# A twelve-stage decoder on eight cores: softmax weights normalized before their transposes, fewer elementwise steps around quantization and factor heads, and a new order of work

## The chip, the cores and the metric

The kernel runs on the 8 cores of one Trainium2 chip. Each core takes 4 of the 32 samples, holds a copy of every weight it needs and talks to no other core. The metric is the device time of the slowest core in microseconds (us). Engines are named as in the profile: PE is the matrix engine TensorE (PEld its weight loads), DVE is VectorE, ACT is ScalarE, POOL is GpSimd, SP is SyncE, whose queue issues the DMAs.

## The reference

`x` is (32, 128, 128): per sample 128 tokens of 128 channels; the context is (32, 77, 128). Four layers of three stages; after each stage `x = layernorm(x + stage(x))`. The stages are named l0a, l0x, l0f, ... l3f (self-attention, cross-attention, feed-forward of layers 0 to 3). Those that the change touches inside:

```
l1a  h = ln(x)*g+b; q,k,v = h @ ternary(qkv_w).T        # 16 heads x 64
     ternary(w) = clip(round(w/s), -1, 1)*s,  s = mean|w| of each row of w
     weights = softmax(q.k/8 inside a band of 32 tokens);  out = (weights @ v) @ ternary(out_w).T
l1x  xn = ln(x)*g+b; out = softmax((xn wq).(ctx wk)/8) @ (ctx wv) @ w_out + b_out; out*tanh(gate)   # 16 x 64
l1f  bitlinear(ln(gelu(bitlinear(ln(x))))), l3f  bitlinear(silu(bitlinear(x))*bitlinear(x))
     bitlinear(x) = (round(x*127/max|x|)*max|x|/127) @ (one scale per matrix, -1/0/1 entries).T + b
l3x  two times  y = ln(y + heads(y)): 8 heads x 16, Q,K,V by small matrices, Q masked the first time (d <= s),
     A = softmax_d(K/2).T V;  heads = softmax_d(Q/2) A, @ Wo.T;  then y = ln(y + E2 D2 silu(E1 D1 y))
```

The other stages are a quantized single-head attention (l0a), masked and biased cross-attentions of 16 heads of 8 (l0x, l2x), routed experts (l0f, l2f), a kernelized attention (l2a) and a causal linear attention (l3a).

## The kernel before, in words

Everything of a core stays in SBUF: `x` as (128 tokens, 4 samples, 128), the weights of a stage, and scratch buffers whose place is shared between stages. Each stage is a Python class or function that hands, for each engine, generator programs: l0a, l0x, l0f, l1a, l1x, l2a, l2x, l2f and l3a one for each of two lanes (`l1a0` does samples 0 and 2, `l1a1` samples 1 and 3), l1f, l3x and l3f one for each sample. The table `ORDER` is a long list of words per engine; `core.run` reads it, and each word advances one program up to its next `yield`. So the table alone sets the order of the instructions on each engine; semaphores make the data right. The last step of each stage program is a drain of its engine; when all engines have drained a stage, SP clears that stage's semaphores and only then issues the weight loads of a stage two or three further on. Where a stage's last word stands in the table therefore also sets when later weights are asked for.

Programs that belong to no stage: `constants` (casts of small rows, `split_rows`, L2463 to L2475) and `ternary` (L1509 to L1636), which turns l1a's weights `w_l1a_qkv` (24 blocks 128x128) and `w_l1a_out` into ternary form in the background of layer 0: row sums of |w| on DVE, reciprocal, multiply-and-round to integers on top of a large constant (`ROUND`; adding it rounds a float, subtracting it leaves the integer), a clip, then on ACT a Relu that completes the clip (L1620, L1621) and 25 multiplications by the row's scale (L1627), 32 PE transposes (L1611) and 8 evictions (L1633).

Wide attention (L1008 to L1490) serves l1a, l1x and l3a. For a sample of l1a or l1x: projections, scores per chunk of heads (four chunks of 4 heads in l1a, three of 6, 6 and 4 in l1x), row maximum on DVE (L1406), exp on ACT per head (L1311), PE transposes of the unnormalized weights (L1183), ACT evictions, products with V (L1193). Meanwhile DVE sums all 16 heads in one instruction (L1414) and takes reciprocals; POOL spreads them to full tiles (L1100); PE turns those tiles (L1205), ACT evicts them (L1329), and DVE multiplies the product in PSUM by them (L1422).

`TokenQuant` (L1688 to L1710) quantizes activations of l1f and l3f: maximum, scale, multiply plus `ROUND`, then `integers` (L1710) subtracts `ROUND` into bf16, which PE transposes and ACT copies. `FactorHeads` and `factor_transformer` (L1968 to L2250) are l3x: softmaxes over 16 channels of q and k as two separate chains on DVE (L2044 to L2069), a mask added on DVE (L2046), and after each half `y + update` on DVE (L2212), whose result the layer norm reads.

At the start SP issues every load (L2425), in the order small constants, `x`, l0a, l0x, ternary.

## Time and profile before

| | us |
|---|---|
| device time, median of 3 runs | 508.14 (506.05 to 523.12) |
| device time of the profiled execution | 507.73 |
| its span, core 7 (the slowest) | 506.0 |
| spans of the other cores | 500.3 to 504.1 |
| busy, core 7: PE / DVE / ACT / POOL | 401.3 / 348.9 / 240.6 / 111.4 |
| mean granted TensorE clock, cores | 0.863 to 0.900 |

The span is the time from the first to the last instruction of one core; what lies around it is 507.73 - 506.0 = 1.7 us. A busy share is an average over twelve stages with different limits, so it is read per stretch. The stretches used below are, roughly: start-up and the head of l0a (0 to 15), l0a and the first half of l0x (15 to 51), the rest of l0x (51 to 78), l0f (78 to 112), l1a and l1x (112 to 237), l1f and l2a (237 to 282), l2x, l2f and l3a (282 to 424), l3x (424 to 474), l3f and the end (474 to 506). Neighbouring stages overlap by some us. The column PEclk is the TensorE clock that was granted, as a share of full speed.

### The profile page before, as it was taken

How to read it: one execution, taken by the hardware profiler on the slowest of the kernel's cores; microseconds unless marked ns; L12 is line 12 of the kernel's file. 1: busy time of each engine (PE TensorE's matmuls, PEld its weight loads, DVE VectorE, ACT ScalarE, POOL GpSimd, SP SyncE). 2: the span in 40 equal slices, each digit the busy share in tenths (PEclk: the TensorE clock that was granted, in tenths of full speed). 3: DMA queues.
4: the chain of work that ended last, by engine and by line, in shares of the span. 5: the costliest groups of instructions: out<-in, count | busy, mean ns of one | idle time of the engine just before them, and what ended most of it. 6: DMA issues, size and time to landing. Idle time of an engine off the chain costs nothing.

```text
span 506.0 us, 8473 instructions; the slowest of 8 cores (500.3 to 506.0 us)
## 1 busy us (share of the span) xinstructions
PE 401.3 (79%) x2920; PEld 318.9 (63%) x2920; DVE 348.9 (69%) x1060; ACT 240.6 (48%) x665; POOL 111.4 (22%) x151
## 2 busy tenths in 40 slices
PE   3358867979999999996466787899999998767443
PEld 2236446867777787885355554699888997645212
DVE  3899843774666736489885668454666566899897
ACT  2219996437656658485151659563221213224231
POOL 4134210111741304042334413100020000101301
PEclk9998965899999999999855799699999999899755
DMA  7703000004000020000160051040002000000000
GB/s 166 244 4 92 1 0 1 1 3 168 0 1 1 1 80 1 0 2 2 34 209 0 1 194 58 0 168 1 1 31 68 1 1 2 1 0 2 0 1 21
DMA packets 10128, 19.75 MB, mean 39 GB/s; under 512 B 2502, under 2 KB 6534, under 8 KB 9574
## 3 DMA queue, kind: packets, MB, share of 16 engines
q1 hardware_dynamic: 10086, 19.22, 12.0%
q8 instruction: 23, 0.38, 0.3%
q14 instruction: 19, 0.16, 0.1%
HBM read 18.95 MB, written 0.26 MB: 38 GB/s over the span
## 4 chain that ended last, share of the span: by engine, by line
PE 53%; DVE 19%; ACT 12%; issue 9%; DMA 2%; POOL 2%; SPq 2%; POOLq 1%; DVEq 0%; ACTq 0%
PE bank L861 5%; PE bank L1126 4%; PE bank L849 4%; PE bank L850 4%; PE bank L1136 4%; PE bank L1238 4%; PE bank L1146 4%; ACT l2x_e L700 3%; PE bank L1167 3%; PE bank L1218 3%; PE bank L610 2%; ACT w_l1a_qkv L1627 2%; PE bank L1156 2%; PE bank L597 1%; ACT l0x_e L700 1%
## 5 line engine op out<-in xcount | busy, mean ns | idle before, releaser
L894 ACT ACTIVATE l2f_sg<-bank 128x256 f32<-128x256 f32 x32 | 11.8, 384 | 26.9 <-PE bank L850 26.9
L943 DVE TENSOR_TENSOR l2f_h<-l2f_sg,bank 128x256 f32<-128x256 f32 x32 | 12.9, 418 | 15.7 <-ACT l2f_sg L894 15.5
L849 PE MATMUL bank<-l2f_xT,l2f_w_l2f_w 128*128 128x256 f32 x64 | 20.4, 402 | 0.0
L850 PE MATMUL bank<-l2f_xT,l2f_w_l2f_w 128*128 128x256 f32 x64 | 20.0, 395 | 0.0
L1311 ACT ACTIVATE l1a_e<-bank,l1a_top 128x128 f32<-128x128 f32 x64 | 17.2, 409 | 4.8 <-DVE l1a_top L1406 4.8
L861 PEld LDWEIGHTS bank<-l2f_w_l2f_w,l2f_h 128*128 128x128 f32 x128 | 18.1, 196 | 1.7 <-DVE l2f_h L943 0.6
L861 PE MATMUL bank<-l2f_w_l2f_w,l2f_h 128*128 128x128 f32 x128 | 18.7, 280 | 0.3 <-DVE l2f_h L943 0.3
L700 ACT ACTIVATE l0x_e<-bank,l0x_top 128x77 f32<-128x77 f32 x64 | 14.9, 383 | 4.7 <-DVE l0x_top L737 4.6
L700 ACT ACTIVATE l2x_e<-l2x_e,l2x_top 128x77 f32<-128x77 f32 x64 | 16.6, 354 | 0.2 <-DVE l2x_top L737 0.2
L1406 DVE TENSOR_REDUCE l1a_top<-bank 128x4 f32<-128x512 f32 x16 | 10.4, 685 | 8.1 <-PE bank L1172 8.0
L1311 ACT ACTIVATE l1x_e<-bank,l1x_top 128x77 f32<-128x77 f32 x64 | 14.9, 358 | 2.2 <-DVE l1x_top L1406 2.2
L1408 DVE TENSOR_TENSOR l3a_w<-bank,w_const 128x512 f32<-128x512 f32 x16 | 10.0, 682 | 8.5 <-PE bank L1167 8.5
L527 POOL TENSOR_TENSOR l0x_kspread<-l0x_kT,w_const 128x1232 f32<-128x1232 f32 x4 | 9.6, 2399 | 27.3 <-ACT l0x_kT L679 27.3
L1218 PEld LDWEIGHTS bank<-l3a_v,l3a_w 128*128 128x128 f32 x128 | 14.7, 192 | 0.8 <-issue 0.8
L1218 PE MATMUL bank<-l3a_v,l3a_w 128*128 128x65 f32 x128 | 14.8, 274 | 0.1
L597 PE MATMUL bank<-l0x_kspread,l0x_q 128*128 128x462 f32 (+1 forms) x24 | 12.4, 605 | 2.4 <-DVE l0x_q L755 2.3
L1676 POOL TENSOR_TENSOR l1f_n_rstd<-l1f_n_ve,w_const 128x1 f32<-128x1 f32 x12 | 8.4, 696 | 26.5 <-DVE l1f_n_ve L1660 26.5
L610 PE MATMUL bank<-w_ident,l2x_e 128*77 128x128 f32 x64 | 11.4, 343 | 3.4 <-ACT l2x_e L700 3.1
L1676 POOL TENSOR_TENSOR l3a_n_rstd<-l3a_n_ve,w_const 128x1 f32<-128x1 f32 x4 | 2.2, 560 | 53.6 <-DVE l3a_n_ve L1660 53.6
L850 PEld LDWEIGHTS bank<-l2f_xT,l2f_w_l2f_w 128*128 128x128 f32 x64 | 12.7, 199 | 1.9
L1676 POOL TENSOR_TENSOR l3x_n_rstd<-l3x_n_ve,w_const 128x1 f32<-128x1 f32 x12 | 6.6, 553 | 32.0 <-DVE l3x_n_ve L1660 31.8
L1414 DVE TENSOR_REDUCE l1a_sums<-l1a_e 128x16 f32<-128x2048 f32 x4 | 9.1, 2285 | 5.8 <-ACT l1a_e L1311 5.8
(530 smaller groups left out, 1263.8 us busy)
## 6 DMA issues: line engine op xcount, KB each, us to landing
l2x_fb<-in_fside SPq DMA_DIRECT2D x4, 616.0 KB, 9.0
l2f_w_l2f_w<-in_l2f_w SPq DMA_DIRECT2D x1, 2048.0 KB, 10.0
w_l1a_qkv<-in_l1a_qkv SPq DMA_DIRECT2D x1, 1536.0 KB, 9.9
l1x_w_l1x_wkv<-in_l1x_wkv SPq DMA_DIRECT2D x1, 1024.0 KB, 7.6
l2f_w_l2f_w<-in_l2f_w SPq DMA_DIRECT2D x1, 1024.0 KB, 12.0
l1f_w_l1f_wide<-in_l1f_wide SPq DMA_DIRECT2D x1, 960.0 KB, 5.2
w_l1a_out<-in_l1a_out SPq DMA_DIRECT2D x1, 512.0 KB, 11.4
w_l1f_w<-in_l1f_w SPq DMA_DIRECT2D x2, 256.0 KB, 10.9
```

The costliest lines, as they stand in the source:

```text
L597: last = pe.matmul(out, q[:, p, :], kspread[:, p, h0:h1, :], start=True, stop=not masked)
L610: last = pe.transpose(bank[p][c][0:S2, j * T:(j + 1) * T], e[:, p, 4 * j + c, :], core.ident)
L700: last = act.activation(e[:, p, h, :], src, ACT.Exp, bias=top[:, p, h:h + 1])
L849: pe.matmul(pg(c, p)[0:m, :], wg, res.xT[:, p, :], start=True, stop=True)
L850: pe.matmul(pu(c, p)[0:m, :], wu, res.xT[:, p, :], start=True, stop=True).then_inc(hidden_done[p], 1)
L861: last = pe.matmul(ybank(y, p)[:, b * D:(b + 1) * D], h[:, p, c % buffers, b * T:(b + 1) * T], w, start=(k == 0 and b == 0), stop=(k == le ...
L1126: last = pe.matmul(bank[p][Q[half]][:, (c % 4) * T:(c % 4 + 1) * T], wq[:, c * 128:(c + 1) * 128], xT[:, p, :], start=True, stop=True)
L1136: last = pe.matmul(bank[p][KB[half]][:, (c % 4) * K:(c % 4 + 1) * K], wk[:, c * 128:(c + 1) * 128], src, start=True, stop=True)
L1146: pe.matmul(bank[p][V[half]][0:K, :], src, wv[:, half * 512:(half + 1) * 512], start=True, stop=True).then_inc(v_done, 1)
L1218: last = pe.matmul(bank[p][OB[c]][:, (h - h0) * (HD + 1):(h - h0 + 1) * (HD + 1)], w[:, p, place[h], :], v[:, p, h, :], start=True, stop=True)
L1238: last = pe.matmul(bank[p][Y][:, 0:D], (oT[:, p] if soft else oT)[:, c, :], wo[:, c, :], start=(c == 0), stop=(c == 7 and not bias_row))
L1311: last = act.activation(e[:, p, h, :], scores_in(p, c)[:, h - h0, :], ACT.Exp, bias=top[:, p, h:h + 1])
```

## The change

1. **Wide softmaxes.** In l1a and l1x DVE now sums, inverts and multiplies `e` chunk by chunk (`normalize_weights`) before PE transposes it. The POOL spread, the eight PE transposes of it per sample, their ACT evictions and the multiplication on DVE go; ACT copies the product with V straight from PSUM into `oT`.
2. **Ternary weights.** Relu and the 25 scalings on ACT go. DVE clips on both sides; q's and k's row scales are folded into `score_scale`, used by l1a's q eviction (now eight 128x128 instead of two 128x512 per sample); v's scales go into the rows of `w_out` in its evictions (eight 128x128 instead of two 128x512); `-ROUND` is a bias in the six evictions of `w_qkv`.
3. **TokenQuant.** `integers` goes; PE transposes the f32 values that still carry `ROUND`, and ACT takes it off as a bias. Two one-column multiplications per sample of l1f and of l3f move from DVE to POOL.
4. **l3x.** q and k share one chain over 256 columns; the mask is added by a bf16 matmul; the three residuals are added by identity matmuls in PSUM, which the norms read; the last norm adds `x + b` prepared on POOL.
5. **Start-up.** ACT issues seven of the first loads; only one of the bias rows is in the first group, the rest follow later; `split_rows` yields between its steps.
6. **Order.** The whole table `ORDER` is new, drains included.

```diff
-        l0a0 l0a1 l0a0 l0x0 l0a1 l0x1 l0a0 l0a1 l0a0*3 l0a1 l0x0 l0a1*2 l0x0 l0x1 l0x0 l0x1 l0x0*2 l0x1*2
+        l0a0*2 l0a1 l0x0 l0a0 l0a1*2 l0a0*2 l0x1 l0a1 l0x0 l0a1 l0x0 l0a0 l0x1 l0x0*3 l0x1 l0x0*2 l0x1 l0x0*2
...
-                pool.wait_ge(inverted, count(t))
-                for k in range(2):
-                    pairs, of = whole[:, p, 4 * k:4 * k + 4, :], rinv[:, p, 8 * k:8 * k + 8]
-                    last = pool.tensor_copy(pairs.rearrange("p f (a d) -> p (f a) d" if cross else "p f (a d) -> p a f d", a=2),
...
             for c in range(4):
-                pe.wait_ge(exped, count(t, NC, max(chunk_of(4 * c + 3), EB[c])))
+                pe.wait_ge(e_ready, count(t, NC, chunk_of(4 * c + 3)))
+                pe.wait_ge(exped, count(t, NC, EB[c]))
...
-                        for at in range(4):
-                            last = pe.transpose(bank[p][RT[k]][:, at * T:(at + 1) * T], whole[:, p, 4 * k + at, :], core.ident)
...
+                        for c in range(4 * half, 4 * half + 4):
+                            last = act.activation(whole[:, p, c, :], bank[p][Q[half]][:, (c % 4) * T:(c % 4 + 1) * T],
+                                                  ACT.Copy, scale=core.score_scale[:, c:c + 1])
...
-                dve.tensor_tensor(heads, bank[p][PV[half]][:, :], heads, ALU.mult).then_inc(oT_ready, 1)
+        def normalize_weights(t):
+            for c, (h0, h1) in enumerate(CHUNKS):
+                if c:
+                    yield
+                dve.wait_ge(exped, count(t, NC, c))
+                dve.tensor_reduce(sums[:, p, h0:h1], e[:, p, h0:h1, :], AX.X, ALU.add).then_inc(summed, 1)
+                dve.wait_ge(summed, count(t, NC, c))
+                dve.reciprocal(rinv[:, p, h0:h1], sums[:, p, h0:h1]).then_inc(inverted, 1)
+                yield
+                dve.wait_ge(inverted, count(t, NC, c))
+                dve.tensor_tensor(e[:, p, h0:h1, :], e[:, p, h0:h1, :],
+                                  rinv[:, p, h0:h1].unsqueeze(2).to_broadcast([P, h1 - h0, K]), ALU.mult).then_inc(e_ready, 1)
...
-        dve.tensor_scalar(w_qkv[:, :, :], w_qkv[:, :, :], ROUND + 1, -ROUND, ALU.min, ALU.add)
-        dve.tensor_scalar(w_out[:, :], w_out[:, :], ROUND + 1, -ROUND, ALU.min, ALU.add).then_inc(step, 1)
+        dve.tensor_scalar(w_out[:, :], w_out[:, :], ROUND + 1, ROUND - 1, ALU.min, ALU.max).then_inc(clipped, 1)
+        dve.tensor_scalar(w_qkv[:, :, :], w_qkv[:, :, :], ROUND + 1, ROUND - 1, ALU.min, ALU.max)
+        dve.wait_ge(clipped, 1)
+        dve.tensor_scalar(w_out[:, :], w_out[:, :], -ROUND, row_scale[:, nb:nb + 1], ALU.add, ALU.mult).then_inc(step, 1)
...
-        act.activation(w_qkv[:, :, :], w_qkv[:, :, :], ACT.Relu, bias=core.ones_sq[:, 0:1])
...
-            last = act.activation(w, w, ACT.Identity, scale=row_scale[:, j:j + 1], bias=row_less[:, j:j + 1])
...
-        dve.tensor_scalar(self.q[:, t], self.t[:, t], -ROUND, None, ALU.add).then_inc(self.ready, 1)
...
+        pool.wait_ge(q1.back_ready, n)
+        pool.tensor_scalar(f1[:, t, :], q1.back[:, t, :], mean[:, 0:1], None, ALU.mult).then_inc(f1_ready, 1)
...
-        pe.transpose(bank[t][:, :].bitcast(BF16)[:, 0:T], q1.q[:, t, 0, :], core.identb[:, :]).then_inc(a_turned, 1)
+        pe.transpose(bank[t][:, 0:T], q1.t[:, t, 0, :], core.ident).then_inc(a_turned, 1)
...
+                pe.matmul(self.by_head(self.area(t, k)), self.core.identb[:, :],
+                          self.core.diagb[:, :].unsqueeze(1).to_broadcast([P, self.H, self.E]), start=False, stop=True)
...
+        pe.matmul(self.area(t, 0), self.core.ident, before, start=True, stop=False)
...
-            dve.tensor_tensor(s[:, t], area(t, 0).unsqueeze(1), before, ALU.add).then_inc(y_summed[k], 1)
...
+            for tile, dram, group in beside:
+                act.dma_start(tile, dram).then_inc(core.loaded[group][0], 16)
```

Three places of the new order; before first, then the change. ACT, second half of l0x (L1627 and L1620 are the ternary preparation, the others l0x: L700/L704 exp, L708/L712 evictions, L715/L719 and L720/L724 the output side):

```order
L700 ACTIVATE l0x_e<-bank,l0x_top 128x77 x4
L1627 ACTIVATE w_l1a_qkv<-w_l1a_qkv,row_less,row_scale 128x128 x6
L720 ACTIVATE l0x_y<-bank 128x128
L708 ACTIVATE l0x_eT<-bank 77x512 x2
L1627 ACTIVATE w_l1a_qkv<-w_l1a_qkv,row_less,row_scale 128x128 x6
L708 ACTIVATE l0x_eT<-bank 77x512 x2
L1627 ACTIVATE w_l1a_qkv<-w_l1a_qkv,row_less,row_scale 128x128 x6
L715 ACTIVATE l0x_rT<-bank 128x128
L1627 ACTIVATE w_l1a_out<-w_l1a_out,row_less,row_scale 128x1024
L720 ACTIVATE l0x_y<-bank 128x128
```

```order
L704 ACTIVATE l0x_e<-bank,l0x_top 128x77 x16
L724 ACTIVATE l0x_y<-bank 128x128
L712 ACTIVATE l0x_eT<-bank 77x512 x3
L704 ACTIVATE l0x_e<-bank,l0x_top 128x77 x16
L712 ACTIVATE l0x_eT<-bank 77x512 x3
L719 ACTIVATE l0x_rT<-bank 128x128
L712 ACTIVATE l0x_eT<-bank 77x512
L724 ACTIVATE l0x_y<-bank 128x128
L712 ACTIVATE l0x_eT<-bank 77x512
L719 ACTIVATE l0x_rT<-bank 128x128
L724 ACTIVATE l0x_y<-bank 128x128
L320 ACTIVATE l0f_xT<-bank 128x256
```

The ternary words are gone from this place; the six evictions of `w_qkv` (now L1606) and the eight of `w_out` follow in l0f.

PE, first samples of l1a (L1167/L1159 scores, L1172/L1164 band mask, L1183/L1176 transposes of `e`, L1193/L1186 products with V, L1205 transposes of the spread reciprocals, L1238/L1215 output projection):

```order
L1146 MATMUL bank<-w_l1a_qkv,l1a_xT 128x512 x2
L1183 MATMUL bank<-w_ident,l1a_e 128x128 x12
L1193 MATMUL bank<-l1a_w,l1a_v 64x128 x8
L1205 MATMUL bank<-w_ident,l1a_qT 128x128 x8
L1167 MATMUL bank<-l1a_kT,l1a_qT 128x128 x8
L1172 MATMUL bank<-bandb,identb 128x512 x2
L1167 MATMUL bank<-l1a_kT,l1a_qT 128x128 x8
L1172 MATMUL bank<-bandb,identb 128x512 x2
L1193 MATMUL bank<-l1a_w,l1a_v 64x128 x8
L1183 MATMUL bank<-w_ident,l1a_e 128x128 x12
```

```order
L1128 MATMUL bank<-l1a_xT,w_l1a_qkv 128x128 x8
L1176 MATMUL bank<-w_ident,l1a_e 128x128 x4
L1138 MATMUL bank<-w_l1a_qkv,l1a_xT 128x512 x2
L1176 MATMUL bank<-w_ident,l1a_e 128x128 x8
L1159 MATMUL bank<-l1a_kT,l1a_qT 128x128 x8
L1164 MATMUL bank<-bandb,identb 128x512 x2
L1159 MATMUL bank<-l1a_kT,l1a_qT 128x128 x8
L1164 MATMUL bank<-bandb,identb 128x512 x2
L1176 MATMUL bank<-w_ident,l1a_e 128x128 x4
L1186 MATMUL bank<-l1a_w,l1a_v 64x128 x16
L1108 MATMUL bank<-w_ident,l1a_xn 128x128
L1215 MATMUL bank<-w_l1a_out,l1a_oT 128x128 x8
```

The transposes of the reciprocals are gone; those of `e` now stand in more pieces, with other work between them.

DVE, start of l3x, before the low part of sample 1 and the normalization of sample 0, now both samples (L2044/L2026 row maxima, L2046 mask, L2052, L2055/L2028 subtraction, L2065 to L2069/L2036 to L2040 normalization):

```order
L2044 TENSOR_REDUCE l3x_top<-bank 128x8
L2046 TENSOR_TENSOR l3x_q<-bank,w_const 128x128
L2050 TENSOR_REDUCE l3x_top<-l3x_q 128x8
L2052 TENSOR_TENSOR l3x_k<-bank,l3x_top 128x128
L2055 TENSOR_TENSOR l3x_q<-l3x_q,l3x_top 128x128
L2065 TENSOR_REDUCE l3x_tot<-l3x_k 128x8
L2067 RECIPROCAL l3x_tot<-l3x_tot 128x8
L2069 TENSOR_TENSOR l3x_k<-l3x_k,l3x_tot 128x128
L2065 TENSOR_REDUCE l3x_tot<-l3x_q 128x8
L2067 RECIPROCAL l3x_tot<-l3x_tot 128x8
L2069 TENSOR_TENSOR l3x_q<-l3x_q,l3x_tot 128x128
```

```order
L2026 TENSOR_REDUCE l3x_top<-bank 128x16
L2028 TENSOR_TENSOR l3x_qk<-bank,l3x_top 128x256
L2026 TENSOR_REDUCE l3x_top<-bank 128x16
L2028 TENSOR_TENSOR l3x_qk<-bank,l3x_top 128x256
L2036 TENSOR_REDUCE l3x_tot<-l3x_qk 128x16
L2038 RECIPROCAL l3x_tot<-l3x_tot 128x16
L2040 TENSOR_TENSOR l3x_qk<-l3x_qk,l3x_tot 128x256
L2036 TENSOR_REDUCE l3x_tot<-l3x_qk 128x16
L2038 RECIPROCAL l3x_tot<-l3x_tot 128x16
L2040 TENSOR_TENSOR l3x_qk<-l3x_qk,l3x_tot 128x256
```

The five rows before L2065 and the six behind it, for one sample, are now two and three, each over 256 columns.

## Rows read from the trace of the kernel before

**Rows 1.** Windows, core 7: stretch, its us, busy us of PE, PEld, DVE, ACT, POOL, PEclk, DMA share, GB/s.

```profile
0.00:15.00 15.00, 5.45 (x17) 4.06 (x18) 6.27 (x22) 2.99 (x6) 5.59 (x12) 1.00 0.78 184
15.00:51.00 36.00, 22.69 (x141) 14.63 (x139) 32.68 (x85) 16.64 (x59) 12.15 (x9) 0.95 0.31 101
51.00:78.00 27.00, 18.90 (x150) 12.38 (x146) 16.77 (x42) 26.39 (x76) 4.38 (x9) 0.82 0.00 1
78.00:112.00 34.00, 29.91 (x159) 25.02 (x159) 21.85 (x94) 16.02 (x29) 3.83 (x6) 0.79 0.00 1
112.00:237.00 125.00, 117.79 (x1032) 96.75 (x1030) 78.69 (x174) 83.37 (x235) 39.91 (x51) 1.00 0.07 26
237.00:282.00 45.00, 28.10 (x168) 21.79 (x169) 33.56 (x114) 14.09 (x30) 17.84 (x22) 0.66 0.22 68
...
424.00:474.00 50.00, 36.39 (x220) 28.32 (x219) 44.95 (x184) 16.98 (x60) 6.68 (x13) 0.97 0.00 1
474.00:506.00 32.00, 10.26 (x48) 4.46 (x46) 26.11 (x101) 6.53 (x13) 5.06 (x9) 0.50 0.03 8
```

**Rows 2.** ScalarE groups, 15 to 112 us: busy us, mean ns, idle before and releaser.

```profile
L1627 ACT ACTIVATE w_l1a_qkv<-w_l1a_qkv,row_less,row_scale 128x128 f32<-128x128 f32 x24 | 9.9, 560 | 0.0
...
L1633 ACT ACTIVATE w_l1a_qkv<-bank 128x512 f32<-128x512 f32 x6 | 3.4, 596 | 3.3 <-PE bank L1611 3.3
...
L1620 ACT ACTIVATE w_l1a_qkv<-w_l1a_qkv,ones_sq 128x3072 f32<-128x3072 f32 x1 | 2.9, 2859 | 1.0 <-DVE w_l1a_out L1556 1.0
```

**Rows 3.** Timeline, 0 to 16 us: start, duration, instruction, idle time before and its releaser.

```profile
3.52 0.43 SPq L2425 DMA_DIRECT2D w_rows<-in_rows  x1
...
9.34 0.23 DVE L2456 CAST ident<-w_ident 128x128 f16<-128x128 f32 x1 [7.44 <-DMA w_rows<-in_rows]
...
11.41 0.40 PE L2397 MATMUL bank<-bias_parts,pick 96*128 96x256 bf16 x1 [2.12 <-DVE bias_parts L2473]
...
13.96 0.68 PE L584 MATMUL bank<-w_cT,l0x_w_l0x_wk 128*128 128x77 f32 x2 [2.15 <-DMA l0x_w_l0x_wp<-in_l0x_wp]
```

**Rows 4.** Timeline, 45 to 56 us: a GpSimd instruction and two of VectorE.

```profile
46.85 1.75 DVE L1555 TENSOR_SCALAR w_l1a_qkv<-w_l1a_qkv 128x3072 f32<-128x3072 f32 x1
...
47.90 2.82 POOL L527 TENSOR_TENSOR l0x_kspread<-l0x_kT,w_const 128x1232 f32<-128x1232 f32 x1 [2.08 <-ACT l0x_kT L679]
...
48.52 2.74 DVE L1556 TENSOR_SCALAR w_l1a_out<-w_l1a_out 128x1024 f32<-128x1024 f32 x1
```

**Rows 5.** TensorE groups, 112 to 243 us.

```profile
L1205 PE MATMUL bank<-w_ident,l1x_qT 128*128 128x128 f32 x32 | 5.1, 280 | 3.5 <-ACT l1x_oT L1329 2.9 <-POOL l1x_qT L1100 0.6
```

**Rows 6.** VectorE groups, 112 to 243 us.

```profile
L1414 DVE TENSOR_REDUCE l1a_sums<-l1a_e 128x16 f32<-128x2048 f32 x4 | 9.1, 2285 | 5.8 <-ACT l1a_e L1311 5.8
...
L1422 DVE TENSOR_TENSOR l1a_oT<-bank,l1a_oT 128x512 f32<-128x512 f32 x8 | 5.2, 674 | 0.2 <-ACT l1a_oT L1329 0.2
```

**Rows 7.** GpSimd groups, 112 to 243 us.

```profile
L1100 POOL COPY l1x_qT<-l1x_rinv 128x512 f32<-128x512 f32 x8 | 4.7, 612 | 10.9 <-DVE l1x_rinv L1416 10.9
```

**Rows 8.** Chain of waits, over the span: start, duration, link.

```profile
160.49 0.87 PE bank L1183 x8
...
249.88 2.98 DMA l2a_w_l2a_wo<-in_l2a_wo
```

**Rows 9.** VectorE groups, 424 to 506 us.

```profile
L2067 DVE RECIPROCAL l3x_tot<-l3x_tot 128x8 f32<-128x8 f32 (+1 forms) x16 | 3.2, 202 | 0.5
...
L1710 DVE TENSOR_SCALAR l3f_q_q<-l3f_q_t 128x128 bf16<-128x128 f32 (+1 forms) x8 | 2.6, 327 | 0.3
L2069 DVE TENSOR_TENSOR l3x_q<-l3x_q,l3x_tot 128x128 f32<-128x128 f32 x8 | 2.3, 292 | 0.3
...
L2212 DVE TENSOR_TENSOR l3x_s<-bank,l3x_y 128x128 f32<-128x128 f32 x8 | 2.3, 286 | 0.9 <-PE bank L2175 0.6 <-PE bank L2017 0.2
```

**Rows 10.** VectorE groups, 237 to 282 us.

```profile
L1942 DVE TENSOR_REDUCE l2a_top<-bank 128x32 f32<-128x256 f32 x4 | 1.5, 418 | 0.0
```

**Rows 11.** GpSimd groups, 424 to 506 us.

```profile
L1676 POOL TENSOR_TENSOR l3f_n_rstd<-l3f_n_ve,w_const 128x1 f32<-128x1 f32 x4 | 2.3, 573 | 15.5 <-DVE l3f_n_ve L1660 15.5
```

## The prediction on record

> **What bounds the kernel now.** I read the windows first, cut where stages end [rows 1]. They show which engine fills each stretch, and that no engine fills all. DVE is busy 32.7 of 36 us from 15 to 51, ACT 26.4 of 27 from 51 to 78, PE 29.9 of 34 (at a granted clock of 0.79) from 78 to 112 and 117.8 of 125 from 112 to 237, DVE again 33.6 of 45 in l1f and l2a, 45.0 of 50 in l3x and 26.1 of 32 in l3f. So a saving counts where its engine is that of the stretch, and DVE and ACT savings in l1a and l1x count little. Then I read the groups of those engines for the instructions that the change removes, the timeline for the start and for one overlap, and the chain of waits for the pitch of a transpose and for a late weight load.
>
> The sum is made against the profiled execution, 507.7 us; the median of the runs, 508.1, is 0.4 above it, so the forecast stands for either. From one run to the next this kernel can tell about 2% (10 us) from no change; "same" below means 498 to 518.
>
> **A. Start to the end of l0x (0 to 78 us).** Start: VectorE waits until 9.34 for the bias rows, issued at 3.52, before it casts the identity; PE's bias matmul comes at 11.41, and at 13.96 PE still waits for an l0x weight [rows 3]. With one row in the first group and two queues issuing, I take 1 us; nothing if the transfers and not their issue are the limit (DMA share 0.78 [rows 1]), 3 at most. From 15 to 51, DVE loses five reductions that move into l0f and keeps the rest: I take 3. From 51 to 78, ACT loses L1620 (2.9) and the 24 scalings of L1627 (9.9) [rows 2], and their two smaller fellows for `w_out`: with those about 15 of its 26.4 busy us. The next are PE (18.9) and DVE (16.8) [rows 1], so the stretch can fall from 27 to 19, which is 8. The six wide evictions of `w_qkv` (0.60 each [rows 2]) stay and move behind. **Sum -12; ends -4 (DVE, already 91% busy before, holds both halves back) and -18 (DVE's 49.5 us of 15 to 78 packed with hardly a gap).**
>
> **B. l0f (78 to 112).** PE had 29.9 us of work at clock 0.79, following a stretch in which ACT starved it (0.82) [rows 1]. At full clock the same work would take 29.9 x 0.79 = 23.6. Against this, ACT now does 14 ternary evictions there, and DVE five reductions, at 16.0 and 21.9 busy of 34. I take 40% of the 6.3: **-2.5; ends 0 and -7.**
>
> **C. l1a and l1x (112 to 237).** PE is the bound. It loses 64 transposes (32 in l1x [rows 5], by the same code as many in l1a). A transpose costs PE 0.87 / 8 = 0.109 us in a full row of them [rows 8], so 7.0; the waits ahead of those in l1x were 3.5 [rows 5]. Gain at most 10.5. New is a wait: the transposes of `e` no longer follow the exp but a sum, a reciprocal and a multiplication on DVE. Neither instruction exists yet in this shape; a chunk of 4 heads is a quarter of L1414, 2.285 / 4 = 0.57, the multiplication of 512 columns is like L1422, 0.67 [rows 6], the reciprocal like L2067, 0.20 [rows 9]: 1.45 us per chunk, for 4 chunks in l1a and 3 in l1x of each sample, 28 in all. Two lanes share PE, and the other lane's scores, projections and products cover one such chain at a time. If one chunk per sample is exposed, 8 x 1.45 = 11.6 eats the gain. DVE's work grows by about 4 x 1.45 - (2.285 + 0.20 + 2 x 0.67) = 2.0 per l1a sample and less in l1x, to some 91 of 118 us; ACT's by the narrower q evictions, 8 x 0.41 (9.9 / 24 [rows 2]) less 2 x 0.60, 2.1 per l1a sample, to 92: neither is the bound. POOL's eight copies per stage (0.61 each [rows 7]) and the wait for them are gone from the path. **-7; ends -10.5 and +2.**
>
> **D. l1f and l2a (237 to 282).** DVE loses eight `integers` at about 0.33 and eight one-column multiplications at about 0.20 (rates of L1710 and L2067 [rows 9]), 4.2 in all. PE, at clock 0.66, works in f32 instead of bf16 for the transposes. POOL makes the factor in about 0.57, the price of its other one-column work [rows 11], beside a transpose, an eviction and a matmul: hidden; without that cover 8 x 0.57 = 4.6. **-2; ends 0 and -4.2.**
>
> **E. l3x (424 to 474).** DVE is 90% busy. Per sample it had 17 wide operations and 4 reciprocals for the softmaxes of both halves: 17 x 0.29 (L2069, also bound to the reductions) + 4 x 0.20 = 5.7 [rows 9]. Now it has 8 operations over 256 columns, 0.42 each as the one of that width [rows 10], and 2 reciprocals: 3.75. Four additions at 0.286 [rows 9] go to PE and POOL, 1.1. Together 3.1 per sample, 12.3 in all. PE gets 16 matmuls more, 1.7 us at the pitch of a transpose and 4.5 at full latency, on top of 36.4; so PE is next at 38 to 41 of the new 40. I take **-9.5; ends -4 and -12.3.**
>
> **F. l3f and the end (474 to 506).** The same 4.2 leaves DVE (busy 26.1 of 32, the clock at 0.50); what stays is a chain over DVE, PE and ACT. **-3; ends -1 and -4.2.**
>
> **G. Order.** Drains stand later in the new table (on DVE, l0a's after about half of l0x, l2a's in the middle of l2x), so weight loads are asked for later; one was already late, 2.98 us for l2a's output weight [rows 8]. **+1; ends 0 and +5.** l2x, l2f and l3a keep their instructions: 0.
>
> Sum: -12 - 2.5 - 7 - 2 - 9.5 - 3 + 1 = -35.0, and 507.7 - 35.0 = 472.7, so **473 us**.
>
> **Rivals.**
> *Dense packing (0.10).* Every term at its good end: -18 - 7 - 10.5 - 4.2 - 12.3 - 4.2 = -56, 451 us. For it: the order as a whole is new. Against it: DVE's total would have to be nearly gapless in layer 0 and in l3x together.
> *Normalization exposed (0.13).* Two chunks per sample wait on PE: 16 x 1.45 = 23 less 10.5 is +12.7 where C has -7, so 493 us. For it: PE already waited for its spread tiles, and DVE serves both lanes in one order. Against it: at 94% busy PE nearly always had other work.
> *The next engine takes over (0.13).* Half of A and half of E: DVE in layer 0, PE in l3x. 473 + 6 + 4.8 = 484 us.
> *Collisions of DVE and POOL (0.05).* One multiplication over 1024 columns took 2.74 us beside a POOL instruction that started 0.6 us before it, while the same over 3072 columns just ahead took 1.75 [rows 4]. At that pace 1024 columns are 0.58, so 2.16 were lost: VectorE ended 0.5 us behind POOL. The 28 new multiplications read two SBUF tensors. POOL without its copies is busy (39.9 - 9.4) / 125 = 24% of that stretch, so 7 of 28 would meet it; at a mean POOL instruction of 39.9 / 51 = 0.8 us this is 5.5 us, at 2.16 it is 15: 478 to 488, likeliest 478. The Trainium skill (SBUF — State Buffer, section "Who interferes with whom") says that a VectorE instruction with two SBUF inputs and a GpSimd instruction that reads SBUF block each other for the whole instruction; by that rule every such meeting costs, and the overlap in the trace agrees in its kind, for an instruction with one input.
> *No net gain (0.03).* All bad ends: -4 + 2 - 4 - 1 + 5 = -2, 506 us.
> *Slower (0.04).* All 28 chunks stand on PE's path: 40.6 less 10.5 is +30 in C, thus 473 + 37 = 510; and a PE that waits loses its clock, as in l1f and l2a, where it is busy 28.1 of 45 and is granted 0.66 [rows 1]. PE's 110 us at 0.85 instead of 1.00 take 19 more: 529 us. It decides once over 24 of the 28 are exposed at full clock, or about half of them with that clock. Against it: a chunk's 1.45 us is shorter than what PE has to do for the other lane.
>
> **Numbers.** The forecast's own case has 0.52. Its ends, added as independent, give about 463 to 487. The range takes in the exposed case at 493 and most of the packed one: **452 to 495**. Faster by over 2%: all but the last two, 0.93 less a little for their overlap, 0.92. Within 2%: 0.05; slower by over 2%: 0.03.
>
> **What would show it.** In the profile after: 15 to the end of l0x near 52 us with DVE over 90% busy; l0f at a clock above 0.85; l1a and l1x near 118 us, PE over 93% busy at 1.00, and the wait ahead of the transposes of `e`, released by DVE, under 5 us in all; l3x near 40 us with DVE at about 33 busy; l3f near 29. Wrong would be: long PE waits for the multiplication of `e`, a clock below 0.95 in l1a or l1x, multiplications far above 0.67 beside POOL, or a weight transfer as releaser at a stage's start.

## The result: 487.9 us, and the profile after

| | before | changed |
|---|---|---|
| device time, median | 508.81 us (4 runs) | 487.92 us (4 runs, 486.1 to 489.3) |
| ratio to before, 95% interval | 1 | 0.9605 [0.9546, 0.9663] |
| span of the profiled core | 506.0 (core 7) | 484.3 (core 1) |
| busy, profiled core: PE / DVE / ACT / POOL | 401.3 / 348.9 / 240.6 / 111.4 | 401.9 / 343.7 / 233.6 / 108.8 |

By the ratio the kernel is 20.1 us faster, 4% of its time, where 34.7 were forecast from 507.7. (Some executions fall into a slower state, with a lower granted clock on one die, like the one of 523.12 us among the four of before; ratios are of the others alone.) The windows of the changed kernel, cut at its own ends of stages (columns as in [rows 1]):

```profile
15.00:49.00 34.00, 25.04 (x161) 15.61 (x159) 31.38 (x82) 17.01 (x60) 12.01 (x10) 0.85 0.16 53
49.00:69.00 20.00, 14.82 (x127) 9.83 (x123) 14.52 (x39) 12.46 (x46) 3.36 (x7) 0.83 0.23 60
69.00:108.00 39.00, 34.74 (x197) 27.74 (x196) 26.95 (x105) 22.51 (x46) 5.06 (x8) 0.87 0.01 1
108.00:171.00 63.00, 56.09 (x517) 44.79 (x518) 45.73 (x108) 41.17 (x127) 18.08 (x18) 0.97 0.11 35
171.00:232.00 61.00, 57.22 (x478) 48.24 (x477) 44.11 (x120) 43.42 (x125) 13.65 (x19) 0.97 0.05 17
232.00:267.00 35.00, 19.29 (x83) 14.18 (x80) 24.58 (x79) 8.43 (x18) 16.17 (x22) 0.56 0.30 88
...
421.00:463.00 42.00, 34.10 (x195) 25.12 (x194) 36.86 (x134) 15.47 (x46) 9.32 (x18) 0.98 0.00 1
463.00:484.30 21.30, 11.89 (x45) 5.69 (x44) 16.82 (x58) 6.86 (x12) 5.10 (x12) 0.50 0.04 13
```

They answer to [rows 1] like this: 15 to the end of l0x took 63 us and takes 54; l0f has clock 0.87 instead of 0.79, but fills 39 us instead of 34, with ternary evictions and first work of l1a in it; l1a and l1x fill 124 us at 0.97, PE busy 113 of them. The clock of l1a and l1x was 1.00 before. The line from 421, l3a's last matmul, has no counterpart in [rows 1], where l3x is cut at 424, 8 us ahead of that matmul. For an account by stage I took from both timelines the end of the last matmul of each stage, and later the same for d_l0f, the first experiment below:

| end of | before | changed | d_l0f | gain, changed (d_l0f) | forecast |
|---|---|---|---|---|---|
| l0x | 77.9 | 69.1 | 70.0 | 8.8 (7.9) | 12 (A) |
| l1x | 244.6 | 232.0 | 226.1 | 3.8 (10.6) | 9.5 (B, C) |
| l2a | 290.4 | 280.2 | 273.5 | -2.4 (-1.6) | 2 (D) |
| l3a | 432.1 | 421.2 | 414.4 | 0.7 (0.8) | 0 |
| span | 506.0 | 484.3 | 479.8 | 10.8 (8.5) | 12.5 (E, F) |

So about 6 us were missing between l0x and l1x, 4 in l1f and l2a, 3 before and 2 at the end (G's +1 stands in no row). (The table is of the slowest core of each trace, and cores of one run differ by 2 to 6 us, so single us of it are not to be read. The medians over the eight cores of the same executions give the gains 7.4, 4.6, -2.9, 0.3 and 10.5, and for d_l0f 8.2, 10.8, -2.4, -0.2 and 8.8.)

The 0.7 of the row of l3a is a sum of larger parts. l2x takes 2.8 us more than before (33.1 to 35.9), l2f 4.8 less (50.1 to 45.3) and l3a 1.3 more, though none of their instructions changed. In l2f the granted clock was another, before first, then the change (some neighbours' matmuls lie in the window, 18 more before):

```profile
323.50:373.60 50.10, 48.88 (x285) 44.07 (x285) 28.38 (x108) 19.83 (x43) 1.40 (x3) 0.93 0.12 43
...
316.10:361.40 45.30, 44.42 (x267) 39.66 (x267) 27.28 (x106) 19.20 (x42) 1.40 (x3) 1.00 0.13 47
```

At 50.1 x 0.07 the clock is some 3.5 of the 4.8 us, by estimate. The forecast's 0 for these three stages came out because their parts nearly cancel.

**What was late.** The waits of the changed kernel from 108 to 171 us (engine, tile and line, released by; us in total, times, longest):

```profile
DVE l1a_xn L1663 <- POOL l1a_n_rstd L1657: 5.6, 1, 5.6
PE bank L1159 <- DVE l1a_v L1371: 4.2, 2, 3.8
...
PEld bank L1176 <- DVE l1a_e L1405: 0.9, 2, 0.7
...
PE bank L1176 <- DVE l1a_e L1405: 0.5, 1, 0.5
```

The two waits for the normalized weights (`l1a_e`, L1405) are small, 1.4 us in l1a; from 171 to 232 us there are 1.3 us of them in l1x. The large one is VectorE's for a norm on GpSimd, and PE's for the `v` that VectorE evicts behind it. GpSimd's timeline shows why the norm (L1657) is late:

```profile
113.97 1.15 POOL L1570 TENSOR_SCALAR w_l1f_w<-w_l1f_w 128x512 f32<-128x512 f32 x1 [0.22 <-issue]
130.15 0.61 POOL L1570 TENSOR_SCALAR w_l1f_w<-w_l1f_w 128x512 f32<-128x512 f32 x1 [15.03 <-SPq L2413]
130.80 2.16 POOL L1084 MEMSET l1x_kT<- 128x2464 f32 x1
...
136.35 1.80 POOL L1086 MEMSET l1x_v<- 96x2048 f32 x1
138.13 0.55 POOL L1657 TENSOR_TENSOR l1a_n_rstd<-l1a_n_ve,w_const 128x1 f32<-128x1 f32 x1
```

GpSimd stood still for 15.03 us until SP cleared a stage, then worked off one ternary step and three fills of l1x's buffers, 8.0 us together, and only then the norm. The chain of waits shows what SP had waited for (start, duration, link):

```profile
129.78 0.06 DVEq L270
...
129.92 0.08 SPq L2413
...
130.80 2.16 POOL l1x_kT L1084
...
138.15 0.53 POOL l1a_n_rstd L1657
...
138.78 0.35 DVE l1a_xn L1663
...
140.47 1.95 PE bank L1159 x16
```

VectorE's step at 129.78 (L270) is its drain of l0f. l0f's last arithmetic on VectorE ended at 111.3; in the old table the drain stood right behind it, and SP's clearing was done by 115.5. In the new table it stands 22 and 26 steps later, among those of l1a.

A second late drain stands before l2a:

```profile
235.93 0.43 DVEq L270
...
241.60 0.43 POOLq L270
...
242.17 0.33 SPq L2417
...
243.49 2.62 DMA l2a_w_l2a_wo<-in_l2a_wo
...
246.20 0.67 PE bank L315 x2
```

VectorE drained one part of l1x at 235.93, GpSimd the last at 241.60; only then came l2a's weights, and PE at 246.20. Before the change SP asked for them right at l1x's end [rows 8].

### The profile page after: what moved, and what is told of

It reads as the page before. It is cut to its first block, busy times and chain, and to the rows that moved or that the text cites. A ratio compares the mean times of both kernels' runs of the same rounds, so it can differ in the third digit from the quotient of the medians.

```text
span 484.3 us, 8369 instructions; the slowest of 8 cores (481.8 to 484.3 us)
## 1 busy us (share of the span) xinstructions
PE 401.9 (83%) x2884; PEld 315.3 (65%) x2884; DVE 343.7 (71%) x1023; ACT 233.6 (48%) x660; POOL 108.8 (22%) x155
## 4 chain that ended last, share of the span: by engine, by line
PE 55%; DVE 18%; ACT 11%; issue 7%; POOL 4%; DMA 2%; POOLq 1%; SPq 1%; DVEq 1%; ACTq 1%
PE bank L865 4%; PE bank L1138 4%; PE bank L1118 4%; PE bank L1128 4%; PE bank L853 4%; PE bank L1215 4%; PE bank L1159 4%; PE bank L854 3%; PE bank L1198 3%; PE bank L614 3%; PE bank L1186 2%; ACT l2x_e L704 2%; PE bank L601 2%; ACT l0x_e L704 1%; PE bank L631 1%
## 5 line engine op out<-in xcount | busy, mean ns | idle before, releaser
L898 ACT ACTIVATE l2f_sg<-bank 128x256 f32<-128x256 f32 x32 | 11.4, 383 | 24.9 <-PE bank L854 24.8
L853 PE MATMUL bank<-l2f_xT,l2f_w_l2f_w 128*128 128x256 f32 x64 | 19.3, 383 | 0.1
L854 PE MATMUL bank<-l2f_xT,l2f_w_l2f_w 128*128 128x256 f32 x64 | 19.0, 379 | 0.0
L704 ACT ACTIVATE l2x_e<-l2x_e,l2x_top 128x77 f32<-128x77 f32 x64 | 16.8, 351 | 0.2 <-DVE l2x_top L741 0.2
L704 ACT ACTIVATE l0x_e<-bank,l0x_top 128x77 f32<-128x77 f32 x64 | 14.3, 350 | 2.8 <-DVE l0x_top L741 2.8
L614 PE MATMUL bank<-w_ident,l2x_e 128*77 128x128 f32 x64 | 11.4, 340 | 3.6 <-ACT l2x_e L704 3.6
L1286 ACT ACTIVATE l3a_v<-bank 128x512 f32<-128x512 f32 x8 | 4.7, 598 | 19.9 <-PE bank L1138 19.9
L1159 PE MATMUL bank<-l1a_kT,l1a_qT 64*128 64x128 f32 x128 | 10.4, 307 | 4.2 <-DVE l1a_v L1371 4.2
L531 POOL TENSOR_TENSOR l2x_kspread<-l2x_kT,w_const 128x1232 f32<-128x1232 f32 x4 | 9.0, 2257 | 21.5 <-ACT l2x_kT L683 21.5
L614 PE MATMUL bank<-w_ident,l0x_e 128*77 128x128 f32 x64 | 10.6, 315 | 3.8 <-ACT l0x_e L704 3.7
L1159 PEld LDWEIGHTS bank<-l1a_kT,l1a_qT 64*128 64x128 f32 x128 | 8.9, 209 | 7.1 <-issue 7.1
L1657 POOL TENSOR_TENSOR l1x_n_rstd<-l1x_n_ve,w_const 128x1 f32<-128x1 f32 x8 | 4.9, 606 | 38.7 <-DVE l1x_n_ve L1641 38.6
## 6 DMA issues: line engine op xcount, KB each, us to landing
w_l1a_qkv<-in_l1a_qkv SPq DMA_DIRECT2D x1, 1536.0 KB, 10.6
w_l1a_out<-in_l1a_out SPq DMA_DIRECT2D x1, 512.0 KB, 12.5
w_l1f_w<-in_l1f_w SPq DMA_DIRECT2D x2, 256.0 KB, 10.8
```

The lines of the kernel that those rows point to most:

```text
L614: last = pe.transpose(bank[p][c][0:S2, j * T:(j + 1) * T], e[:, p, 4 * j + c, :], core.ident)
L704: last = act.activation(e[:, p, h, :], src, ACT.Exp, bias=top[:, p, h:h + 1])
L853: pe.matmul(pg(c, p)[0:m, :], wg, res.xT[:, p, :], start=True, stop=True)
L854: pe.matmul(pu(c, p)[0:m, :], wu, res.xT[:, p, :], start=True, stop=True).then_inc(hidden_done[p], 1)
L1159: last[a] = pe.matmul(bank[p][2 * half + a][:, at * K:(at + 1) * K], whole[rows, p, f, :], padded[rows, p, f, :], start=(at == 0), stop=(k ...
```

## The experiments

Ratios are to before on the same chip, with their 95% intervals; one hundredth is 5.1 us. All edits are to the changed kernel. The drains first.

**d_l0f.** VectorE's drains of l0f moved (words of its row of the table; the last word of a name is the drain):

```diff
-        l0f0 l1a0*2 l0f1 l1a1*2 l0f1*3 l1a0 l0f1*2 l1a0*2 l0f1 l1a0*8 l0f0 l1a0*2 l1a1 l1a0*2 l1a1*6 l1a0 l1a1*6 l0f1 l1a1
+        l0f0*2 l1a0*2 l0f1 l1a1*2 l0f1*3 l1a0 l0f1*2 l1a0*2 l0f1*2 l1a0*10 l1a1 l1a0*2 l1a1*6 l1a0 l1a1*7
```

> Only the order table is edited: VectorE's last step of l0f (its drain) moves 22 and 26 steps forward, right behind l0f's last arithmetic step on that engine. Theory 'late drains': in the changed kernel SP clears l0f at 129.9 us because VectorE drains it at 129.8, in the middle of l1a; GpSimd then fills l1x's buffers for 7.4 us, and l1a's norm stands behind that fill, so VectorE waits 5.6 us and the matrix engine 4 to 7. With the drain at about 112 us the fill is done before the norm is due: 3 to 6 us faster than the changed kernel, about 483. Rival 'normalization': l1a lost its gain to the sum, reciprocal and multiplication ahead of the transposes; then this edit gives under 1 us, about 488.

Measured: 482.29 us, ratio 0.9509 [0.9465, 0.9552]; in the same job d_l1x has 486.61 and nowait 486.50, so the edit is worth 4 to 5 us. GpSimd's fills and the norm behind them in its timeline:

```profile
114.93 1.84 POOL L1571 TENSOR_SCALAR w_l1f_w<-w_l1f_w 128x512 f32<-128x512 f32 x2 [0.22 <-SPq L2414]
116.81 2.15 POOL L1085 MEMSET l1x_kT<- 128x2464 f32 x1
...
122.35 1.81 POOL L1087 MEMSET l1x_v<- 96x2048 f32 x1
125.76 0.60 POOL L1658 TENSOR_TENSOR l1a_n_rstd<-l1a_n_ve,w_const 128x1 f32<-128x1 f32 x1 [1.60 <-DVE l1a_n_ve L1642]
```

The fill ran from 116.8 to 124.2 and the norm at 125.8, 12.4 us sooner than before the edit. The theory of the late drains holds for l0f. Part of what the stall cost was clock: l1a, at 0.97 for 63.0 us in the changed kernel, is

```profile
108.30:165.60 57.30, 53.97 (x515) 43.54 (x515) 46.25 (x109) 41.08 (x126) 18.17 (x18) 1.00 0.10 38
```

here, with PE busy 54.0 us instead of 56.1.

**d_l1x and d_both.** The same for l1x: d_l1x moves GpSimd's two drains (first pair of lines); d_both has d_l0f's edit, this one and the second pair, VectorE's drains of l1x.

```diff
-        l1x0 l1f1 l1f2 l1x0 l1f0 l1f1 l1x1 l1f2 l1f3 l1f2 l1f3 l1x1
+        l1x0*2 l1f1 l1f2 l1f0 l1f1 l1x1*2 l1f2 l1f3 l1f2 l1f3
...
-        l1x0 l1f2 l1f1 l1f0 l1x1 l1f2*3 l1x1 l1f1 l1x0 l1f3 l1f2 l1f1 l1f3 l1f1 l1x1
+        l1x0*2 l1f2 l1f1 l1f0 l1x1 l1f2*3 l1x1*2 l1f1 l1f3 l1f2 l1f1 l1f3 l1f1
```

> Only the order table is edited: GpSimd's last step of l1x (its drain) moves 2 and 4 steps forward, ahead of steps of l1f that wait for their norms. Theory 'late drains': SP asked for l2a's weights at 242.2 us because GpSimd's drain of l1x came at 241.6, while VectorE had drained it by 236.4. The weights come about 5 us earlier and l2a with them: 3 to 5 us faster than the changed kernel, about 484. Rival: l1f's own chain on VectorE sets the end of this stretch whenever l2a starts; then under 1 us, 487 to 488.

> Only the order table is edited: the two drains of l0f on VectorE as in d_l0f, and those of l1x on VectorE (9 and 6 steps forward) and on GpSimd (2 and 4). In d_l1x, where GpSimd alone was moved, SP still asked for l2a's weights at 241.5 us, right behind a drain of VectorE at 240.9. Theory 'late drains': now the weights are asked for at about 5 us behind l1x's end less, and l2a starts earlier: 2 to 5 us below d_l0f (482.3), 477 to 480. Rival 'l1f sets it': in d_l1x the x that l2a needs was written by l1f at 245.8 us, as late as the weights came; then within 1 us of d_l0f.

Measured: d_l1x 486.61, 0.9607 [0.9537, 0.9676]; d_both 484.13, 0.9496 [0.9475, 0.9516]. In d_both SP asks for l2a's weights 1.0 us behind VectorE's last instruction of l1x (230.1), where it was 5.8 us in the changed kernel,

```profile
231.10 0.33 SPq L2418 DMA_DIRECT2D l2a_w_l2a_wq<-in_l2a_wq  x1
```

and yet l2a does not start 5 us behind l1x's end, as the chain of waits shows:

```profile
234.96 0.55 POOL l1f_n_rstd L1658
...
235.79 2.21 issue
238.00 0.65 POOLq L271
...
238.68 0.36 DVE w_x L1664
...
239.17 0.68 PE bank L316 x2
```

Between the norm that GpSimd does for l1f at 234.96 and the write of `x` on VectorE at 238.68 (L1664) there is a gap of 2.21 us and a drain; PE turns `x` for l2a at 239.17. The rival holds: l1f's own chain was as late as the weights. The second late drain stood on the chain and cost next to nothing: d_l1x is at the changed kernel's ratio, and d_both at d_l0f's within the intervals.

**pool_order.** Is the queue on GpSimd the whole of the 5 us? The drains stay late, only the fill goes behind the norms.

```diff
-        ternary l1x1 ternary l1x0 l1a1 l1a0 ternary*2
+        ternary*2 l1a1 l1a0 l1x1 l1x0 ternary*2
```

> Only GpSimd's order is edited: the first steps of l1x (which wait for SP's clearing of l0f and then fill l1x's buffers) stand behind the two norms of l1a that stood behind them. The drains stay late. Theory 'the norm was queued behind the fill': the wait of VectorE for l1a's norm goes (5.6 us) although SP clears l0f at 130 us as before; gain close to d_l0f's, 4 to 6 us, 482 to 484. Rival 'the late weights of l1x or the late start of its fill cost it': then less than half of d_l0f's gain comes, 486 to 488.

Measured: 487.76 us, 0.9626 [0.9609, 0.9643]: no gain, though the norm is on time. Its timeline (all engines, 126 to 147 us) has two other things in the way:

```profile
126.56 0.60 POOL L1658 TENSOR_TENSOR l1a_n_rstd<-l1a_n_ve,w_const 128x1 f32<-128x1 f32 x1 [9.20 <-DVE l1a_n_ve L1642]
...
131.66 0.20 ACT L1333 ACTIVATE l1x_tanh_gate<-w_cols 128x1 f32<-128x1 f32 x1 [2.40 <-SPq L2414]
...
141.13 3.51 POOL L1086 MEMSET l1x_w<- 96x4096 f32 x1
...
142.55 3.92 DVE L1664 TENSOR_SCALAR w_x<-l1a_r,l1a_n_mv,l1a_n_rstd 128x128 f32<-128x128 f32 x1
...
144.58 1.80 POOL L1087 MEMSET l1x_v<- 96x2048 f32 x1
```

ScalarE too has a first step of l1x in the middle of l1a (`tanh_gate`) and waits 2.40 us for the clearing. And the fill, now at 139 to 146, meets VectorE's write of `x` (L1664), which usually takes 0.34 us: it starts at 142.55 and ends at 146.47, when the last fill (144.58 + 1.80 = 146.38) is done. Both stand on the trace's chain of waits (`tanh_gate` at 131.66 behind SP's clearing, and 3.81 us of L1664 from 142.63), and the clock of l1a is 0.97 again. My account of the loss was too narrow: a late clearing holds each engine whose first step of the next stage stands early, and here the fill cost as much where it met an instruction of VectorE on the path. That these two make up the whole 5 us is not shown, as neither was moved by itself. The Trainium skill says this of such a meeting (SBUF — State Buffer, section "Who interferes with whom"): a VectorE instruction in a mode with two ports and a GpSimd one exclude each other for the whole instruction. The 3.6 us here fit this, though no view shows the mode that L1664 ran in.

**d_all2.** On every engine each drain up to l3a's right behind the last step before it, drains in the order of the stages. (That order matters: SP counts an engine's drains, of whichever stage they are. In d_all, where l2a's drains stood ahead of the last of l1f's, SP could clear `l1f_y_done` ahead of an increment by PE, so there is no time for it.) A piece of PE's row:

```diff
-        l1x1 l1f0 l1x1 l1f0 l1f2 l1x1 l1f2 l1f1*2 l1f3*2 l2a0*2 l1f2 l1f0 l2a0 l1f2 l2a0*2 l2x0 l2a0 l1f3 l2x0 l1f1 l1f3 l2x0
+        l1x1 l1f0 l1x1*2 l1f0*2 l1f2*2 l1f1*3 l1f3*2 l2a0*2 l1f2 l2a0 l1f2*2 l2a0*2 l2x0 l2a0 l1f3 l2x0 l1f3
```

> Only the order table is edited: on all engines the drain of every stage up to l3a stands right behind that stage's last arithmetic step on that engine, stages in their order. Of some 25 clearings only l0f's was late enough to hold anything (5.6 us); if an early drain is free this is like d_both, 0.95 of before, 481 to 484. Rival 'drains are dear on the path': each early drain makes its engine wait until its last write has landed, 0.1 to 0.4 us, some 40 of them on the matrix engine and VectorE, a third on the path: 4 to 6 us more than d_both, 486 to 490.

Measured: 482.56 us, 0.9512 [0.9491, 0.9534], with d_both at 0.9496 and d_l0f at 0.9509. Moving all the others buys nothing, and costs nothing that is measured, with intervals of about 1 us to each side (2 for d_l0f). Of the new table's drains only those of l0f on VectorE mattered.

**nowait and nowait_d.** What the normalization ahead of the transposes costs: the same instructions, but the products go aside and PE takes the weights as they come from exp (unnormalized attention in l1a and l1x). nowait is this edit of the changed kernel, nowait_d the same of d_both.

```diff
-                pe.wait_ge(e_ready, count(t, NC, chunk_of(4 * c + 3)))
-                pe.wait_ge(exped, count(t, NC, EB[c]))
+                pe.wait_ge(exped, count(t, NC, max(chunk_of(4 * c + 3), EB[c])))
...
-                dve.tensor_tensor(e[:, p, h0:h1, :], e[:, p, h0:h1, :],
+                dve.tensor_tensor(aside[:, p, 0:h1 - h0, :], e[:, p, h0:h1, :],
```

> Leaves out the use of the normalized weights in l1a and l1x: VectorE does the same sums, reciprocals and multiplications, but writes the products to a buffer aside, and the matrix engine transposes the weights as they come from exp, as soon as they are there. All instructions stay, only the wait of the transposes for VectorE goes (the kernel computes unnormalized attention in these two stages). Theory 'normalization exposed' (two chunks a sample): 10 to 20 us faster than the changed kernel, below 478. Theory 'hidden, the loss is the drains': the trace shows 0.9 us and 1.3 us of such waits in the two stages, so 0 to 3 us faster, 485 to 488.

> d_both with the edit of nowait: the products of the normalization go aside in l1a and l1x and the matrix engine transposes the weights straight from exp, so that only its wait for VectorE is gone (the kernel computes unnormalized attention in these two stages). In nowait the stall behind l0f's late drain may have covered such waits; here it is gone. Theory 'hidden': within 2 us of d_both, ratio 0.946 to 0.952. Rival 'exposed once the stall is gone': 4 us or more below d_both, ratio under 0.942.

Measured: nowait 486.50, 0.9587 [0.9541, 0.9633], no difference that shows against 0.9605; nowait_d 480.80, 0.9428 [0.9399, 0.9457], 3.5 us below d_both (by their intervals 1 to 6). It falls between the two expectations. In the two traces l1x ends at 225.7 (d_both) and 224.9 (nowait_d), so some 1 us of it is seen where the waits are (1.1 by the medians over the cores). Most of the rest appears in l2x and l2f, which the edit doesn't touch: 35.9 us at a granted clock of 0.86 against 34.7 at 0.89, and 47.9 at 0.94 against 46.2 at 0.98. In each pair the time multiplied by the clock is nearly the same, so this rest goes with the clock; why the clock differs is left open. Either way, the exposed case (23 us) is excluded.

**turns_back.** The 64 transposes back on PE, read by nothing.

```diff
                 last.then_inc(o_done, 1)
+                if half == 0:
+                    RT = (1, 1) if cross else (1, 3)
+                    for k in range(2):
+                        pe.wait_ge(w_ready, count(t, 4, EB.index(RT[k])))
+                        for at in range(4):
+                            pe.transpose(bank[p][RT[k]][:, at * T:(at + 1) * T], whole[:, p, 4 * k + at, :], core.ident)
```

> The changed kernel with the 64 transposes that the change took from the matrix engine in l1a and l1x put back at their old place, between the two halves of the product with V; nothing reads them, and neither GpSimd's copies nor ScalarE's evictions come back, so this prices the matrix engine's part alone. The prediction: 64 at 0.109 us in a stretch where the matrix engine is the bound, 7.0 us: 494 to 496. Rival: the matrix engine had idle time in l1a in the changed kernel (about 7 of 63 us), and some of the transposes fall into it: 2 to 5 us, 490 to 493.

Measured: 491.74 us, 0.9695 [0.9673, 0.9718]; pool_order, equal in time to the changed kernel, had 487.76 on the same chip. So 4.0 us (by the ratios 3.5 to pool_order and 4.6 to the changed kernel), not 7.0. In its trace they look as before [rows 5]:

```profile
L1194 PE MATMUL bank<-w_ident,l1a_qT 128*128 128x128 f32 x32 | 4.6, 281 | 0.6 <-ACT l1a_w L1307 0.6
```

**act_back.** ScalarE's ternary load back, as 27 copies in place in the second half of l0x (six more words in its row of the table).

```diff
     def scalar(act):
+        yield
+        act.wait_ge(core.filled, 1)
+        act.wait_ge(step, 5)
+        act.activation(w_qkv[:, :, :], w_qkv[:, :, :], ACT.Copy)
+        act.activation(w_out[:, :], w_out[:, :], ACT.Copy).then_inc(lifted, 1)
+        yield
+        act.wait_ge(lifted, 1)
+        for j, w in enumerate(rows):
+            if j and j % 6 == 0:
+                yield
+            last = act.activation(w, w, ACT.Copy)
+        last.then_inc(scaled, 1)
```

> The changed kernel with the load that it took off ScalarE in l0x put back: two activations over all of l1a's ternary weights and 25 over their blocks, as copies in place, at the same place as before (second half of l0x), and the matrix engine's ternary transposes wait for them. The term for layer 0 in the prediction has 8 us for their removal, behind which VectorE is next. If so: 6 to 9 us slower than the changed kernel, 494 to 497. Rival 'VectorE holds l0x': VectorE was 78% busy in that stretch and ScalarE had 6 us of idle time in its last 10; then 2 to 5 us slower, 490 to 493.

Measured: 496.25 us, 0.9733 [0.971, 0.9756], 6.5 us over the changed kernel. l0x's last matmul ends at 75.6 instead of 69.1. The window from 49 to there, and the group of the 24 block copies:

```profile
49.00:75.60 26.60, 16.12 (x139) 10.48 (x139) 15.53 (x45) 22.04 (x75) 3.36 (x7) 0.78 0.20 45
```

```profile
L1615 ACT ACTIVATE w_l1a_qkv<-w_l1a_qkv 128x128 f32<-128x128 f32 x24 | 5.2, 300 | 0.0
```

ACT is busy 22.0 of 26.6 us, and PE's clock is 0.78 where the changed kernel's 49 to 69 has 0.83. The copies are quicker than the scalings were (5.2 us for 24, against 9.9 [rows 2]), so only some 10 of the 15 us are back. They cost 6.5; what all 15 would cost is not measured, but hardly less.

**start_sp.** All first loads on SP's queue again.

```diff
-    return x + core.stages[0].loads + core.stages[1].loads + late, beside
+    return x + core.stages[0].loads + beside + core.stages[1].loads + late, []
```

> The seven loads that ScalarE's queue issues at the start go back to SP's queue, behind l0a's weights and ahead of l0x's, as before; the split of the bias rows into a first one and the rest stays. The prediction had 1 us for the start. By the trace SP's issues are 0.47 us apart, so the bias row would be asked for at 3.5 instead of 1.2 us and l0x's weights 3.3 us later. Theory: 1 to 3 us slower, 489 to 491. Rival 'bandwidth, not issue, is the limit (DMA share 0.82)': within 0.5 us of the changed kernel.

Measured: 489.24 us, 0.9647 [0.9621, 0.9674]; 1.5 us over pool_order in the same job, with intervals that touch. The second queue is worth about 1 to 2 us, as in the theory.

**f_dve.** The factors on VectorE again (l1f shown; l3f alike).

```diff
-        pool.wait_ge(q1.back_ready, n)
-        pool.tensor_scalar(f1[:, t, :], q1.back[:, t, :], mean[:, 0:1], None, ALU.mult).then_inc(f1_ready, 1)
...
         q1.round(dve, t, n, a[:, t])
+        dve.tensor_scalar(f1[:, t, :], q1.back[:, t, :], mean[:, 0:1], None, ALU.mult).then_inc(f1_ready, 1)
```

> The one-column factors of l1f and l3f are computed on VectorE again, one instruction of about 0.12 to 0.20 us behind each rounding, as before the change, and no longer on GpSimd (0.29 us each there). Theory 'GpSimd was the wrong place': in l1f GpSimd works through norms and factors in one order and each wait of it holds the other sample's norm; going back gives 1 to 4 us in l1f, 484 to 487. Rival (as predicted): hidden on GpSimd, and VectorE's 16 instructions cost 1 to 3 us, 489 to 491.

Measured: 492.34 us, 0.9649 [0.9621, 0.9677]: 2.2 us by the ratio, though the intervals overlap. In its trace l1f and l2a take 48.7 us (48.1 in the changed kernel), and l2f, which the edit doesn't touch, 47.9 at a granted clock of 0.94 instead of 45.3 at 1.00, so the 2.2 can't be put down to the factors. The theory that GpSimd was the wrong place falls.

**l3x_old.** The code of l3x (`FactorHeads` and `factor_transformer`, whole) as before the change; the second and the eighth step of each of its programs on VectorE stand twice in the table. Two places of it:

```diff
-            m.dve_normalize(dve, t)
+            m.dve_normalize(dve, t, 1)
+            yield
+            m.dve_normalize(dve, t, 0)
...
-        def moments(k, ready):
+        def add(k, before, ready):
             dve.wait_ge(ready, n)
-            norms[k].dve_moments(dve, t, n, area(t, 0).unsqueeze(1))
+            dve.tensor_tensor(s[:, t], area(t, 0).unsqueeze(1), before, ALU.add).then_inc(y_summed[k], 1)
+            dve.wait_ge(y_summed[k], n)
+            norms[k].dve_moments(dve, t, n, s[:, t])
```

> l3x as before the change, in the new order: separate softmax chains of q and k, the mask and the residual additions on VectorE; its two extra VectorE steps stand right behind the steps they belonged to. The prediction gave the change of l3x 9.5 us (VectorE's 12.3 less what the matrix engine takes up): 497 to 500. Rival 'the next engine took over': l3x ended only 1.4 us shorter by the matrix engine's last instruction of the stage, so it is worth 3 to 6 us: 491 to 494.

Measured: 495.48 us, 0.9714 [0.9695, 0.9732]: 5.5 us by the ratios, by their intervals some 2 to 9, in the upper half of the rival; the time itself lies between the two expectations. Its trace puts l3x's own part higher: from l3a's last matmul to the end it takes 70.4 us, the changed kernel 63.1. The instructions themselves are as priced; VectorE's groups in the changed kernel from 415 us on:

```profile
L2040 DVE TENSOR_TENSOR l3x_qk<-l3x_qk,l3x_tot 128x256 f32<-128x256 f32 x8 | 3.4, 425 | 0.3
...
L2026 DVE TENSOR_REDUCE l3x_top<-bank 128x16 f32<-128x256 f32 x8 | 3.4, 422 | 1.8 <-PE bank L1971 1.6
L2036 DVE TENSOR_REDUCE l3x_tot<-l3x_qk 128x16 f32<-128x256 f32 x8 | 3.3, 409 | 0.3 <-ACT l3x_qk L2009 0.2
...
L2038 DVE RECIPROCAL l3x_tot<-l3x_tot 128x16 f32<-128x16 f32 x8 | 2.0, 253 | 0.3
```

Four instructions over 256 columns take 0.41 to 0.43 us, the reciprocal of 16 columns 0.25.

## Why the prediction was right, and where its sizes were wrong

The time lies in the range and the direction is right; the forecast of 473 was 15 us too low. Step by step:

**A (-12): found -8.8.** The load of ScalarE was worth about 6.5 us or more (8 taken), the start 1 to 2 (1 taken). What did not come were most of the 3 us for the five reductions: DVE is busy 31.4 of 34 us from 15 to 49, as dense as before, so the removed work shortened the stretch by 2 us. From 15 to the end of l0x DVE is busy 45.9 of 54 us, 85% and not above 90, and in l0x's second half 73%: no engine fills it, so the waits between engines count. PE's granted clock also fell, from 0.95 to 0.85 in 15 to 49; what that cost was not tried.

**B and C (-9.5): found -3.8, and -10.6 once l0f's drain is moved.** The mechanism was as forecast, at other sizes, once the drain is moved. Transposes: 3.5 to 4.6 us instead of 7.0; PE, busy 56 of 63 us in the changed l1a, has gaps that can take some of them. Normalization: the instructions took what the nearest rows gave,

```profile
L1405 DVE TENSOR_TENSOR l1a_e<-l1a_e,l1a_rinv 128x512 f32<-128x512 f32 x16 | 11.1, 691 | 0.5
L1400 DVE TENSOR_REDUCE l1a_sums<-l1a_e 128x4 f32<-128x512 f32 x16 | 10.9, 679 | 1.9 <-ACT l1a_e L1294 1.7
...
L1402 DVE RECIPROCAL l1a_rinv<-l1a_sums 128x4 f32<-128x4 f32 x16 | 2.9, 178 | 0.6
```

0.68 + 0.18 + 0.69 = 1.55 us for a chunk of 4 heads (1.45 estimated), but nearly all of it is hidden: the waits of PE for it are 1.4 us in l1a and 1.3 in l1x, nowait found nothing that shows, and nowait_d 1 us where the waits are. The clock of l0f rose to 0.87 and its window from 34 us to 39, with ternary evictions and l1a's first work mixed in, so B's own gain can't be told.

**G (+1, at most +5): the step that failed.** The late drains were read off the order and priced by weight loads alone; those of l1x, asked for at 130, had slack, as PE's first matmul of l1x stands at 168. What they really held was SP's clearing, and behind it every first step of a stage that stands early on another engine: GpSimd's fill of l1x, a norm of l1a behind that fill, and ScalarE's `tanh_gate`. With the clock that l1a lost, that was worth 4.9 us of ratio (0.9605 to 0.9509), at the bad end of the bound, and by the stage table 6.8 at l1x's end. The prediction named what is queued behind SP and forgot who waits for SP on other engines. (The 2.98 us that it read for l2a's weight are the transfer's link in the chain; PE itself waited 1.39 us for it.)

**D (-2): found +2.4, +1.6 without the late drain.** The term had the sign wrong. The instructions went, and the factor took GpSimd 0.29 us instead of 0.57, but l1f's chain through VectorE and GpSimd's norms set the pace, and l2a started 9.8 us behind l1x's last VectorE instruction (236.4 to 246.2) where it had been 4.7 (248.3 to 253.0). The saving fell where it counts little: VectorE's instructions of l1f sum to 39.4 us before and 34.3 after, but what is left of them behind l1x's last one is 18.2 us in both, and the second `x` that l2a needs is written 2.4 us behind that instruction before and 9.4 after. Which step of the new order does this was not tried.

**E and F (-12.5): found -10.8.** l3x alone gave 5.5 by the ratio and 7.3 by the trace of l3x_old, for 9.5: VectorE's groups of l3x sum to 54 us in l3x_old and 43 in the changed kernel, 11 us less (12.3 forecast), and half to two thirds of that came through. This may be the rival "the next engine takes over" in part: DVE is busy 36.9 of 42, PE 34.1 of 42. The last matmul hides where the time went, as VectorE works on l3x for 11.4 us behind it before and 4.5 after; from VectorE's last instruction of l3a to its last of l3x it is 51.1 and 43.3 us, and from there to the end 19.3 and 16.8. So l3f gave about 2.5 of 3; the factors and the subtraction of the rounding offset were not told apart.

**The rivals.** Exposed normalization, 0.13: excluded (nowait, nowait_d). Collisions, 0.05: the 16 multiplications of l1a average 0.69 us, so none lost 2 us. Three that ran next to GpSimd, one of the changed kernel and two of d_l0f:

```profile
113.96 0.69 DVE L1405 TENSOR_TENSOR l1a_e<-l1a_e,l1a_rinv 128x512 f32<-128x512 f32 x1
...
116.46 0.85 DVE L1406 TENSOR_TENSOR l1a_e<-l1a_e,l1a_rinv 128x512 f32<-128x512 f32 x1
...
121.31 0.69 DVE L1406 TENSOR_TENSOR l1a_e<-l1a_e,l1a_rinv 128x512 f32<-128x512 f32 x1
```

The second overlapped, for 0.3 us, a GpSimd instruction that reads SBUF and had started ahead of it, and took 0.85; the third ran beside a fill, which only writes, and took 0.69. The first started 0.01 us ahead of a GpSimd instruction that reads SBUF (L1570 at 113.97, above) and kept its 0.69; there it was GpSimd's that took 1.15 us, against 0.61 for the one of the same line and shape at 130.15. The Trainium skill (SBUF — State Buffer, section "Who interferes with whom") says of an instruction with two SBUF inputs that it contends with a GpSimd instruction that reads SBUF and not with one that only writes; these traces agree. At the other end, pool_order's 3.6 us show what a meeting costs when VectorE's instruction is one that a fill does hold. "The next engine takes over", 0.13, names the shortfalls of A and E, but not the largest losses, G's and D's. Slower, 0.04: nothing pointed to it.

**The signs.** Of those that the prediction named, these came: 15 to the end of l0x in 54 us (52), the clock of l0f above 0.85, and waits for `e` of 2.7 us, under 5. These did not: DVE over 90% busy in layer 0, and l1a and l1x near 118 us with PE over 93% busy at 1.00 (124 us, 91%, 0.97). One sign of being wrong stood there: the transfer of `l2a_wo` released l2a's first matmul, at 246.20, as it had before the change at 252.95. Between the 35.0 us of the sum and the 20 measured lie G, D and short sizes in A, C and E. Some 3.5 us by clock in l2f, which no term of the sum has, made up for part of it: that the time came as near as it did is partly luck.

The kernel that beats both is d_both (0.9496) or, within the intervals the same, d_l0f with its one edit (0.9509): a further 1% below the changed kernel.

## What to carry to other kernels

When work is reordered, follow every instruction that only signals, such as a drain or a semaphore's clearing, to all who wait for it, on all engines: who waits is often not the transfer behind it but the first step of the next stage that happens to stand early. Work removed from an engine that was 90% busy or more in its stretch brought half to two thirds of itself in the three cases tried (11 us for 5.5 to 7.3, 10 us for 6.5, 7 us for 3.5 to 4.6), as the rest fell into gaps or onto other waits. And one wait moved by itself, as in pool_order, can leave the time the same, because the same lateness has other ways through. Before a small difference is put down to an edit, look at the granted clock of the stages that the edit doesn't touch.

## What the hardware showed that was not expected

A 128x128 f32 `tensor_scalar` on VectorE (L1664), beside GpSimd's fills, lasted 3.92 us instead of 0.34, and ended 0.1 us behind the last fill. Multiplications of two SBUF tensors beside the same fill kept their 0.69 us. Beside a GpSimd instruction that reads SBUF, the one of the two that started second took longer in both pairs shown (0.85 for 0.69 on VectorE, 1.15 for 0.61 on GpSimd). Drains are cheap: with all of them moved next to the arithmetic they follow, on four engines, the ratio is within 0.002 of that with only l0f's moved. And l2f, with the same instructions in the same order, took 45.3 us at a granted clock of 1.00 (changed kernel) and 47.9 at 0.94 (d_both), so one stage's clock can move the whole by half a percent.
